# Moving VectorE's dequantizations and rotary products out of the first two steps of each query group

### Which function is being tuned?

```python
xn = layernorm(x)                                   # x: 8 x 2048 x 1024, f32
q, k, v = xn @ Wq, xn @ Wk, xn @ Wv                 # 16 heads of 64
q, k = rope(q), rope(k)                             # t * cos + t_rot * sin
p = softmax(where(causal, q @ k.T / 8, -inf))
s = (p @ v) @ Wo
h = layernorm(xn) * gamma + beta
y = silu(h @ dequant(fc1_q, fc1_scales) + b1)       # dequant: (q - 128) * scale, 1024 x 4096
z = y @ dequant(fc2_q, fc2_scales) + b2             # 4096 x 1024
out = x + s * silu(xn + 0.5 * z)
```

### What does the change do?

A function `quiet` gives the first step at or after a given one whose index `c` in its group is 2 or more; the groups of two steps have none. Rotary products with sine and cosine and their sum are each put at such a step, in order, each at least a step behind the last. A dequantization is planned only at such a step, unless it would fall more than three behind its schedule. Scaling, masks, the copies of the fillers and the rotary work of the last pair (`rope7`) stay where they were.

```diff
--- before.py
+++ after.py
@@ -131,6 +131,12 @@
         w += 1.5 if c == 0 else 0.0
         return 1.15 * w if m == 0 else w
 
+    def quiet(self, s):
+
+        while self.steps[s][2] < 2:
+            s += 1
+        return s
+
     def make_steps(self):
 
 
@@ -185,10 +191,11 @@
                         self.due[s + 5].append(("rope7", tg, 0))
                 elif tg == 3:
                     sin = s + (4 if m == 5 else 5)
-                    add = max(sin + 2, 20 * (m - 1))
+                    sin = self.quiet(sin)
+                    cos = self.quiet(sin + 1)
                     self.due[sin].append(("sin", m, j))
-                    self.due[sin + 1].append(("cos", m, j))
-                    self.due[add].append(("add", m, j))
+                    self.due[cos].append(("cos", m, j))
+                    self.due[self.quiet(max(cos + 1, 20 * (m - 1)))].append(("add", m, j))
                 return
             begin(piece, next_bank % 2)
             end(piece, s)
@@ -206,7 +213,7 @@
         done = 0
         run = 0.0
         for s in range(ns):
-            if s > 3 and done < N_ATT:
+            if s > 3 and done < N_ATT and (self.quiet(s) == s or (N_ATT * (s + 1)) // (ns - 13) > done + 3):
                 want = (N_ATT * (s + 1)) // (ns - 13)
                 if want > done and (not self.due[s] or want > done + 1):
                     self.dq[s] = done
```

### Where does the old version spend its time?

One profiled execution on the slowest core, in us unless ns is written; L12 is line 12 of the kernel. 1 busy time (PEld: TensorE's weight loads), 2 busy tenths in 40 slices (PEclk: granted clock), 3 DMA queues, 4 the chain that ended last, 5 costly groups with the idle time before them and its releaser, 6 DMA issues.

```text
span 964.7 us, 15485 instructions; the slowest of 8 cores (958.0 to 964.7 us)
## 1 busy us (share of the span) xinstructions
PE 889.2 (92%) x6494; PEld 448.0 (46%) x6494; DVE 440.8 (46%) x757; ACT 455.2 (47%) x573; POOL 78.6 (8%) x162
## 2 busy tenths in 40 slices
PE   1778889899999999887999999999999999999997
PEld 1455445454645464444444444444444444444443
DVE  3576577676757766766222222100143333433333
ACT  4862778788888888788333333333100000000000
POOL 1332021010101002210000000000000000000000
PEclk9999999999999999968999999999999999999999
DMA  9861977786766855420788777975745524532210
GB/s 232 224 118 38 258 207 200 219 189 194 210 200 185 237 184 199 146 88 26 261 293 263 258 251 246 275 191 184 195 147 151 142 90 129 146 116 89 77 55 33
DMA packets 90021, 167.44 MB, mean 174 GB/s; under 512 B 8176, under 2 KB 44800, under 8 KB 89856
## 3 DMA queue, kind: packets, MB, share of 16 engines
q1 hardware_dynamic: 77168, 148.03, 49.1%
q0 software_dynamic: 12784, 18.43, 10.3%
HBM read 130.31 MB, written 35.66 MB: 172 GB/s over the span
## 4 chain that ended last, share of the span: by engine, by line
PE 72%; DVE 10%; ACT 9%; DMA 6%; issue 2%; POOL 0%; SPq 0%; DVEq 0%; POOLq 0%
PE ps L1197 23%; PE ps L1235 23%; ACT pb L647 7%; PE ps L1024 6%; PE ps L1214 6%; PE ps L1130 5%; PE ps L1149 4%; PE ps L983 4%; DMA swp<-raw 3%; DMA xbuf<-x 2%; DVE raw L759 1%; DVE dqo L749 1%; ACT xnb L608 1%; DMA dqs<-fc_scales 1%; DVE pb L876 1%
## 5 line engine op out<-in xcount | busy, mean ns | idle before, releaser
L647 ACT ACTIVATE pb<-ps,negub 128x1024 bf16<-128x1024 f32 (+1 forms) x320 | 295.1, 982 | 68.9 <-PE ps L1130 66.5
L1197 PE MATMUL ps<-xn,w1t 128*128 128x512 bf16 x1024 | 223.8, 379 | 0.0
L667 ACT ACTIVATE yst<-ps,b 128x512 bf16<-128x512 f32 x128 | 88.0, 687 | 140.4 <-PE ps L1197 140.4
L1197 PEld LDWEIGHTS ps<-xn,w1t 128*128 128x128 bf16 x1024 | 99.5, 98 | 116.8
L673 ACT ACTIVATE tf<-tf 128x512 f32<-128x512 f32 x32 | 20.1, 629 | 257.8 <-DVE tf L953 257.8
L1024 PE MATMUL ps<-xn,wqk 128*128 128x512 bf16 x448 | 118.6, 383 | 1.2 <-DVE nm L783 0.7
L1149 PE MATMUL ps<-v_tm,pb 128*128 128x65 bf16 x2176 | 101.6, 197 | 16.2 <-DVE o_all L892 8.8
L1235 PE MATMUL ps<-w2a,ybuf 128*128 128x512 bf16 x512 | 115.7, 379 | 0.0
L1149 PEld LDWEIGHTS ps<-v_tm,pb 128*128 128x128 bf16 x2176 | 88.3, 99 | 57.8 <-issue 31.5
L1235 PE MATMUL ps<-w2b,ybuf 128*128 128x512 bf16 x500 | 113.1, 379 | 0.0
L1130 PE MATMUL ps<-qk,qk 64*128 64x512 bf16 (+3 forms) x640 | 102.9, 368 | 10.8 <-ACT pb L647 8.7
(11 more groups left out here) (100 smaller groups left out, 550.3 us busy)
## 6 DMA issues: line engine op xcount, KB each, us to landing
dqi<-fc_q SPq DMA_DIRECT2D x64, 512.0 KB, 5.4
dqs<-fc_scales SPq DMA_DIRECT2D x64, 512.0 KB, 6.2
y_spill<-yst SPq DMA_DIRECT2D x32, 512.0 KB, 3.5
ybuf<-y_spill SPq DMA_DIRECT2D x7, 2048.0 KB, 13.1
w_deq<-dqo SPq DMA_DIRECT2D x40, 256.0 KB, 3.0
xbuf<-x SPq DMA_DIRECT2D x16, 512.0 KB, 7.5
w1t<-w_deq SPq DMA_DIRECT2D x32, 256.0 KB, 4.9
xt<-x SPq DMA_DIRECT2D x16, 512.0 KB, 4.1
```

The source lines that it names most:

```text
L647: w.at(e.activation(fap(pbuf[n_done % 6], [[512, 2], [1, n]], offset=off), fap(ps[i], [[512, 2], [1, n]], offset=off), AF.Exp, bias=bias, ...
L667: w.at(e.activation(yst[f % 3][:, 512 * tg:512 * (tg + 1)], ring[n % 4], AF.Silu, bias=b1[:, f:f + 1]), s_fc1, n + 1).then_inc(s_silu, 1)
L1197: last = e.matmul(ring[n % 4], w1t[f % 4][:, 128 * fc:128 * (fc + 1)], xn[:, S * fc + 512 * tg:S * fc + 512 * (tg + 1)], start=(fc == 0), ...
```

### How fast was the old version?

| what | value |
|---|---|
| median of the runs | 963.95 us |
| profiled execution, its own time | 966.21 us |
| span of its slowest core (core 5) | 964.7 us |
| spans of all cores | 958.0 to 964.7 us |
| TensorE busy | 889.2 us (92%) |
| VectorE busy | 440.8 us (46%) |
| ScalarE busy | 455.2 us (47%) |
| TensorE busy from 160 to 300 us | 130.30 of 140.00 us |

### What was predicted before the run?

TensorE was taken to set the pace in the attention, VectorE's work being mostly hidden. New waits of 1.4 us against 1 us credited gave +0.4 us, so 964.3 us, range 961 to 968.

### Faster or slower?

The edit hardly moved the run time (+0.45%).

The changed kernel takes 970.46 us (median of 7 runs, 969.29 upward); the kernel before took 965.59 us (median of 7) beside it. The ratio is 1.0045, 95% interval [1.0027, 1.0063]: slower by 0.45%, some 4.3 us. One slow execution of each kernel (1099.86 us before, 1030.22 us after) doesn't count in the ratio.

The account below looks back on a forecast made before the run.

Parts of the forecast that it names:

- TensorE sets the pace and VectorE matters only where TensorE waits for it: Attention stage: VectorE counts only in two TensorE waits, 8.8 us for scaled output and 7.2 us for masked probabilities.
- what follows the attention is untouched: Feed-forward stage behind the attention: the change leaves it as it was.
- At step 40 the dequantization isn't what TensorE waits for: Step 40, TensorE waiting 1.43 us: VectorE idles 0.49 us after the dequantization, so moving it wins nothing.
- 1 us had been credited: Attention, waits for scaled output: about four of eleven have a moved operation near them, credited with 1 us in all.
- Moved work meets other work behind: Later steps of the groups: moved operations ahead of masks make 3 or 4 new waits of 0.4 us, 1.4 us.
- The strongest slower case: Attention: crowding delays masks and emptying of the fillers' two banks in ten or more steps by 0.4 us each, 968 us.

### Why was the prediction wrong?

The main cause of the measured slowdown: the rule knows no limit on how much work meets in the steps it allows, and at two places it lets dequantizations close up with rotary operations into rows of VectorE work longer than TensorE's slack. At steps 68 and 69 a sum, a sine product, a dequantization, a cosine product and another dequantization of 1.2 us each ran in 5.7 us without a gap; the copy that empties a filler's PSUM bank stood behind them, TensorE waited 2.16 us on every core, and on seven of the eight its granted clock then fell to 0.5 (1.2 GHz), on one of them a mean of 0.72 over the 6.0 us that followed. The 20 steps of this part of the attention (pair 3 of heads) took 3.9 us longer: 2.0 us for the wait, 1.4 us for the lower clock, and 0.5 us that the moved rotary operations cost a few steps earlier. At steps 110 and 111 a sum and a dequantization stood ahead of one diagonal mask and another dequantization ahead of the next, 1.9 us more. With two of the moved dequantizations taken back out of the first place its loss fell from 3.9 to 0.5 us; with a third taken back out of the second its loss fell from 1.9 to 0.8 us, and the whole kernel stood at 1.0001 [0.9979, 1.0022] of the kernel before instead of 1.0045 [1.0027, 1.0063]. The five moves of the first place alone, put into the kernel before, cost that part the same 3.9 us.

The prediction was 964.3 us with a range up to 968, and 970.46 us was measured. Of the 6.2 us between, 1.6 us are the kernel before itself (965.59 us beside the change, 963.95 us when the prediction was made). The change had been put at +0.4 us and made some +4.3 us. Point by point:

- *TensorE sets the pace and VectorE matters only where TensorE waits for it; what follows the attention is untouched.* Right: the part behind the attention took 512.6 us in both kernels, and all of the loss is in the attention, 361.1 to 366.3 us.
- *At step 40 the dequantization isn't what TensorE waits for; nothing is won by moving it.* Right, and exactly so: TensorE's wait before the values was 1.43 us with the dequantization ahead and 1.43 us without it. VectorE idled longer before its copy (1.63 us, before 0.49 us), since it waits there for TensorE. Of the 8.8 us of such waits, 0.4 us went away on the same core; 1 us had been credited.
- *Moved work meets other work behind, with 3 or 4 new waits of 0.4 us, 1.4 us in all.* This step failed, by its size: the two places alone cost 5.8 us. The estimate took two operations in a step, 2.4 us, as the worst case and priced every meeting alike. The plan that the diff makes has a rotary operation and a dequantization together in nine steps, not half a dozen, with three long operations in step 68 and two in step 69. And the estimate had no term for the clock, which made 1.4 of the 3.9 us behind the row of five. New waits for masks there were, five more on one core and 3.0 us in sum (7.2 to 10.2 us), but they aren't the loss by themselves: with three dequantizations taken back they were still 8.0 to 9.0 us a core, and the attention was as short as before. Two operations in each of steps 24 and 25 cost 1.4 us from step 26 to 27, of which 1.1 us came back by step 33; the row of five gave nothing back.
- *The strongest slower case, ten or more delays of 0.4 us by masks and banks, 968 us.* That crowding holds up masks and the emptying of a bank was right, the many equal delays were wrong: two places made 5.8 us, and the six other parts of the attention nearly cancelled. This case was given as the slower one and not forecast; that its 968 us lies near the measured time says little for its sum.

The Trainium skill, page "PSUM — Partial Sum Buffer", section "Engine vs sequencer instructions", says that VectorE's queue is strictly first in, first out. The traces agree: the copy ran only when the fifth operation had ended, 1.4 us after TensorE had filled the bank.

The Trainium skill, page "TensorE: Matmul & The Clock Gate", section "Part 1: The HAM clock gate (the "warmup" mystery)", says that the clock has two states, 1.2 GHz after idleness and 2.4 GHz when the engine is busy. The trace agrees in the levels: 1.00 up to the wait of 2.16 us, then 0.50 (from 260.5 to 262.5 us), then 1.00 again. On one of the eight cores the same wait left the clock at 1.00, so a wait of 2.2 us alone doesn't decide it.

A second effect came out only when parts of the change were undone. Moved dequantizations also move their transfers. With the rotary operations and dequantizations of steps 60 to 67 put back to where they were and all else moved, VectorE waited 2.83 us for the exchanged operand of the sine product of step 60 (landing in 7.3 us, before 4.6 us), the scaling behind it came late, TensorE waited 3.23 us and then ran at a clock of 0.50, and the kernel took 1.0049 [1.0024, 1.0074] of before. With the dequantizations alone moved, VectorE waited 2.1 to 3.3 us for the same operand on every core, and the attention took 366.9 us, though there was no row of five. With the whole change the product stood four steps later and the lateness was hidden. That the closer loads and stores made the exchange late is read from landing times; no run isolated it, and the kernel before has late exchanges of its own at two other products, up to 3.3 us on some cores. On one core such a wait led to the same wait for the filler's copy, 2.0 us.

What stays open: with the rotary operations alone moved the ratio was 0.9971 [0.9952, 0.9991], while the attention became only 0.5 us shorter; and the small gains and losses of the other parts (up to 0.7 us each), with what stayed at the two places (0.5 and 0.8 us), weren't taken apart.

### What carries over to other kernels?

When a rule keeps an in-order engine free in some steps, list what it puts into the others, step by step, and look for the longest row of work ahead of anything that the pacing engine needs: here the two worst places made the cost, not the number of moves, and behind TensorE's wait of 2.2 us the granted clock cost another 1.4 us on seven of eight cores. An operation ahead of a wait isn't its cause if the engine idles between the two; look for the idle time before giving a move any credit. And a moved consumer moves its loads and stores too, so that a part put back alone can meet a transfer which the full change had hidden.

### What did the runs show of the hardware?

- After a wait of TensorE of 2.16 us in a stretch at full clock, the granted clock fell to 0.50 for some microseconds on seven of eight cores (mean 0.72 over 6.0 us on one of them) and stayed at 1.00 on the eighth; after one of 3.23 us it was 0.50 from 240.5 to 246.0 us. After those of 1.43 us at step 40, before and after the change, it stayed at 1.00. After 0.46 and 0.99 us close together it stayed at 1.00 on the eight cores of the changed kernel and fell to 0.56 on a core of another one.
- The same wait in the same kernel costs a core at full clock 2.0 us, and one whose clock falls 1.4 us more: 45.0 against 46.4 to 46.5 us over 20 steps. It was so with the whole change and with its five moves alone.
- Steps repeat to hundredths of a microsecond where no transfer is awaited: from step 111 to 113 the eight cores took 6.11 us with the change (one 6.10) and 4.97 or 4.98 us with three dequantizations back. Where a transfer is awaited they scatter: 2.9 to 5.9 us from step 61 to 62.
- A transfer of 128 KB within a burst of 512 KB loads and 256 KB stores landed in 7.3 us (median of four, one core) against 4.6 us with the stores and loads further apart (one core of the kernel before); the loads themselves went from 5.0 to 7.0 us.
